# One table of 4 KB rows and one gather per slot for the routed experts of a graph network

### What is the reference?

```python
def sage_conv(h, W_l, b_l, W_r):
    aggr = segment_sum(h[src], dst, n) * inv_deg
    return aggr @ W_l + b_l + h @ W_r
for e in range(4):
    h = x
    for l in range(2):
        h = relu(sage_conv(h, Wl[e, l], bl[e, l], Wr[e, l]))
    expert_outs.append(h)
sel = take_along_axis(stack(expert_outs, axis=1), top_i[:, :, None], axis=1)
out = sum(sel * top_v[:, :, None], axis=1)
```

### What was edited?

The two tables become one, `expert_rows`, of rows of 4 KB: a row's first half is the hidden row, its second half the aggregate row. The stores write 2 KB pieces into either half. Each slot has one indirect gather of 4 KB rows in place of two of 2 KB; it waits for the aggregate rows of the experts that the slot may hold and for the aggregate transposes of the slot before, and the transposes of both halves wait for it.

```diff
-        h_rows = nc.dram_tensor("h_rows", [NE * NP, D], F32)
-        agg_rows = nc.dram_tensor("agg_rows", [NE * NP, D], F32)
+        expert_rows = nc.dram_tensor("expert_rows", [NE * NP, 2 * D], F32)
...
             def store_h(m):
                 sp.wait_ge(ex_h_ready, m + 1)
-                sp.dma_start(h_rows[m * P:(m + 1) * P, :], h_nodes[:, m % 2]).then_inc(h_stored[m % 2], 16)
+                sp.dma_start(expert_rows[m * P:(m + 1) * P, 0:D], h_nodes[:, m % 2]).then_inc(h_stored[m % 2], 16)

             def store_agg(m):
                 sp.wait_ge(aggregate_scaled, SC_EX + m + 1)
-                sp.dma_start(agg_rows[m * P:(m + 1) * P, :], agg_nodes[:, m % 2]).then_inc(agg_stored[m % 2], 16)
+                sp.dma_start(expert_rows[m * P:(m + 1) * P, D:2 * D], agg_nodes[:, m % 2]).then_inc(agg_stored[m % 2], 16)
...
             for s_ in range(SLOTS):
                 upto = min(s_, NE - 1) + 1
-                need(g, hidden_rows_transposed, s_)
-                g.indirect_dma_start(slot_gathered[:, 0], None, h_rows[:, :],
-                                     bass.IndirectOffsetOnAxis(ap=slot_records[:, s_, 0:1], axis=0)).then_inc(slot_gathered_h, 16)
                 for i in (0, 1):
                     g.wait_ge(agg_stored[i], 16 * upto * NT // 2)
                 need(g, slot_agg_transposed, s_)
-                g.indirect_dma_start(slot_gathered[:, 1], None, agg_rows[0:upto * NP, :],
-                                     bass.IndirectOffsetOnAxis(ap=slot_records[:, s_, 0:1], axis=0)).then_inc(slot_gathered_agg, 16)
+                g.indirect_dma_start(slot_gathered[:].rearrange("p a f -> p (a f)"), None, expert_rows[0:upto * NP, :],
+                                     bass.IndirectOffsetOnAxis(ap=slot_records[:, s_, 0:1], axis=0)).then_inc(slot_rows_gathered, 16)
                 if s_ >= 4:
                     slot_scatter(s_ - 4)
...
             def slot_transpose(s_):
-                pe.wait_ge(slot_gathered_h, 16 * (s_ + 1))
+                pe.wait_ge(slot_rows_gathered, 16 * (s_ + 1))
                 need(pe, hidden_split, s_ - 1)
...
                 last.then_inc(hidden_rows_transposed, 1)
-                pe.wait_ge(slot_gathered_agg, 16 * (s_ + 1))
                 need(pe, slot_agg_split, s_ - 1)
```

More of the change, by code:

```diff
@@ L523, in build @@
         slot_rows_loaded = sem("slot_rows_loaded")
-        slot_gathered_h = sem("slot_gathered_h")
-        slot_gathered_agg = sem("slot_gathered_agg")
+        slot_rows_gathered = sem("slot_rows_gathered")
         slot_agg_transposed = sem("slot_agg_transposed")
```

### What did one profiled run look like?

How to read it: one execution, slowest core, us unless ns; L and a number is a source line. 1 busy time by engine, 2 the same in 40 slices (tenths; PEclk the granted TensorE clock), 3 DMA queues, 4 the chain that set the end, 5 groups by cost and what they waited for, 6 DMA issues and landing times.

```text
span 1446.2 us, 18911 instructions
## 1 busy us (share of the span) xinstructions
PE 1353.1 (94%) x6325; PEld 1074.7 (74%) x6325; DVE 875.9 (61%) x1458; ACT 531.3 (37%) x899; POOL 420.7 (29%) x562
## 2 busy tenths in 40 slices
PE   6889999999999999999996899499999979999996
PEld 4658887888888888878885688376666758778884
DVE  7767634624625326333333739689999956996555
ACT  7761313332333223333222522155555532332220
POOL 1001100201244102124442403476666622432111
PEclk9999899999999999999998999799999989999998
DMA  3011102433434433753543601589999831100111
GB/s 119 1 53 51 73 29 69 137 138 109 149 115 138 147 118 132 261 196 122 154 138 118 213 0 74 186 299 323 313 305 311 300 119 32 44 22 22 45 44 51
DMA packets 78963, 190.60 MB, mean 132 GB/s; under 512 B 11426, under 2 KB 11938, under 8 KB 76194
## 3 DMA queue, kind: packets, MB, share of 16 engines
q1 hardware_dynamic: 60160, 130.22, 26.1%
q0 software_dynamic: 18720, 59.30, 12.3%
HBM read 141.42 MB, written 48.06 MB: 131 GB/s over the span
## 4 chain that ended last, share of the span: by engine, by line
PE 68%; DVE 15%; DMA 6%; issue 4%; ACT 4%; POOL 2%; SPq 1%; DVEq 0%; ACTq 0%; POOLq 0%
PE banks L2155 13%; PE banks L2131 8%; PE banks L2133 8%; PE banks L2132 8%; PE banks L2119 3%; PE banks L2079 3%; PE banks L2197 3%; PE banks L2199 2%; PE banks L2198 2%; DMA w_raw<-in_w_dram 2%; PE banks L1990 2%; PE banks L2278 2%; PE banks L2281 1%; PE banks L2223 1%; PE banks L2282 1%
## 5 line engine op out<-in xcount | busy, mean ns | idle before, releaser
L2155 PE MATMUL banks<-h_split,adj_src_dst 128*128 128x512 f32 x800 | 182.5, 389 | 0.0
L2155 PEld LDWEIGHTS banks<-h_split,adj_src_dst 128*128 128x128 f32 x800 | 150.1, 188 | 31.0
L2131 PE MATMUL banks<-w_first,x_agg_split 128*128 128x512 f32 x400 | 156.7, 392 | 1.1 <-DVE x_agg_split L1512 1.0
L2132 PE MATMUL banks<-w_first,x_agg_split 128*128 128x512 f32 x400 | 155.7, 389 | 0.0
L2133 PE MATMUL banks<-w_first,x_agg_split 128*128 128x512 f32 x400 | 155.7, 389 | 0.0
L820 POOL TENSOR_TENSOR edge_attr_ahead_split<-edge_attr_ahead,edge_attr_ahead_split 128x512 fp32r<-128x512 f32 x40 | 51.6, 1290 | 312.4 <-ACT edge_attr_ahead_split L1101 312.3
L2131 PE MATMUL banks<-w_hi,split 128*128 128x512 f32 x312 | 128.5, 412 | 6.5 <-DVE split L1852 5.0
L2132 PE MATMUL banks<-w_lo,split 128*128 128x512 f32 x312 | 124.0, 397 | 0.0
L2133 PE MATMUL banks<-w_hi,split 128*128 128x512 f32 x312 | 123.9, 397 | 0.0
L1217 ACT ACTIVATE messages<-banks 128x512 fp32r<-128x512 f32 x118 | 70.6, 598 | 67.3 <-DVE banks L1812 67.2
L2300 PE MATMUL banks<-w_edge_split,edge_attr_split 128*128 128x512 f32 x157 | 77.9, 496 | 10.5 <-DMA edge_attr_split<-edge_attr_low 10.5
(11 more groups left out here) (304 smaller groups left out, 3027.8 us busy)
## 6 DMA issues: line engine op xcount, KB each, us to landing
edge_attr_ahead<-in_edge_attr_dram SPq DMA_DIRECT2D x40, 256.0 KB, 2.9
h_rows<-h_nodes SPq DMA_DIRECT2D x40, 256.0 KB, 2.0
edge_attr_low<-edge_attr_ahead_split SPq DMA_DIRECT2D x40, 256.0 KB, 2.5
agg_rows<-agg_nodes SPq DMA_DIRECT2D x40, 256.0 KB, 2.0
edge_attr_raw<-in_edge_attr_dram SPq DMA_DIRECT2D x40, 256.0 KB, 5.5
edge_attr_split<-edge_attr_low SPq DMA_DIRECT2D x40, 256.0 KB, 4.5
w_stage<-in_w_dram SPq DMA_DIRECT2D x9, 1024.0 KB, 5.1
w_routed_raw<-in_w_dram SPq DMA_DIRECT2D x8, 1024.0 KB, 6.9
```

Of the source, the lines that this page charges most:

```text
L2131: nc.tensor.matmul(out, xh[:, c], wh[:, k, :], start=start and k == 0, stop=False)
L2132: nc.tensor.matmul(out, xh[:, c], wl[:, k, :], start=False, stop=False)
L2155: last = nc.tensor.matmul(psum_bank[2 + m % 2], adj_src_dst[:, k, n * P:(n + 1) * P], h_split[:, half, k], start=k == 0 and half == 0, sto ...
```

### What were the times without the change?

| | |
|---|---|
| time, median of 3 runs | 1447.02 us (1443.26 to 1450.46) |
| time of the profiled execution | 1447.9 us |
| its span | 1446.2 us |
| TensorE busy | 1353.1 us (94%) |
| VectorE busy | 875.9 us (61%) |
| ScalarE busy | 531.3 us (37%) |
| GpSimd busy | 420.7 us (29%) |
| TensorE's share of the chain that ended last | 68% |
| DMA's share of that chain | 6% |

### What was expected?

The prediction took dense TensorE, about 6.3 us a slot, as the bound; the single gather would land some 0.6 us early, so nothing was added: 1447.5 us, no change, with a range of 1442 to 1458.

### What happened to the run time?

New time over old: 1.0035, so close to no change.

| | before | after |
|---|---|---|
| time, median of 20 runs | 1447.26 us | 1452.98 us |
| ratio, 95% interval | | 1.0035 (1.0024 to 1.0046) |
| span of the profiled execution | 1446.2 us | 1453.2 us |
| GpSimd busy | 420.7 us | 396.8 us |
| TensorE busy | 1353.1 us | 1357.0 us |

The changed kernel is slower by 0.35%, about 5.1 us (0.0035 x 1447.26; the two medians differ by 5.7 us). The two spans differ by 7.0 us, but not in the slots alone: the first slot's transposes begin at 614.74 us before and at 618.91 us after, 4.2 us later, and what follows the last slot's transposes is 2.5 us shorter. In all the profiles of this study that start lies anywhere between 611.95 and 619.96 us, whichever way the rows lie. So the slots are compared by stretches inside a profile, from the first transposes of one slot to those of another.

A forecast was written before the change was run, and what follows sets the result against it.

The forecast's parts named there:

- That GpSimd's work and a descriptor issue are saved: On GpSimd's queue in each routed slot: one gather saves one descriptor issue of 0.95 us and its gap of 0.30.
- The start of the gather, at 0.3 us behind the aggregate transposes,: In a routed slot: both groups of transposes end at 691.50, so the one 512 KB gather starts near 691.8.
- The second 256 KB, estimated at 0.8 us,: In the single gather: the added half adds 0.8 us to the 3.6 us landing, so it lands at about 696.2.
- the forecast slack of 0.6 us: In a routed slot: the single gather lands at about 696.2, some 0.6 us before TensorE wants it at 696.80.
- Slack is spent, not TensorE time: In the routed second layer's slots: the later landing uses up slack, about 1.0 us before and 0.6 after, without delaying TensorE.
- in the few slots that already wait the stall changes by a few tenths each way: In slots where TensorE already waits: same bytes move, stalls change by a few tenths; removable waits total near 1 to 2 us.
- The stores keep their 2 KB pieces and stay off the path: In the stores of rows to the table: pieces stay 2 KB and the stores stay off the path; no time charged.
- The strongest way to slower: In 21 slots: doubled gather lands at 5.5 us, 0.5 us late, 10 us in all, 1457 us; slower by over 0.5%: 0.18.

### Why was the prediction right and wrong?

The time of 1452.98 us lies within the range of 1442 to 1458 us, and the change is within 0.5% as forecast. But the likeliest case was no change at all, and the kernel lost 0.35% (0.24 to 0.46%), some 5 us. That the time lies inside the range is owed in part to luck: its upper end, 1458, reaches past the 1457 us of another way to lose, a gather late in 21 slots, which did not come.

**The main cause.** One gather into a tile with one buffer can start only when both halves are free and must land before the first of them is read. In an undisturbed slot it lands about 0.2 us ahead of TensorE, where the aggregate gather before had about 1 us, so a small disturbance of the DMA engines becomes a wait of TensorE. In the late slots, 4 to 22, the kernel took 118.45 us in place of 116.48. With a second output tile alone they took 117.41 us, and with a second tile to gather into beside it 114.60, and the kernel's ratio to the one before fell from 1.0018 to 0.9995. In the slots 2 to 4, where the last three loads of expert weights run, it took 17.96 us in place of 14.64; with slot 3 alone put back to two gathers they took 16.21 us, and the ratio was 1.0015 in place of 1.0035.

The single gather is not all of it. With the table of 4 KB rows kept and all slots put back to two gathers the ratio was 1.0016 (1.0004 to 1.0029). By these ratios a little over half of the loss, 0.19% or some 2.7 us, goes with the single gather, and the rest, 0.16% or some 2.3 us, with the table; the intervals are wide, and the split is rough.

**That GpSimd's work and a descriptor issue are saved** was right and worth nothing: GpSimd's busy time fell by 23.9 us, and TensorE did not wait for it.

**The start of the gather, at 0.3 us behind the aggregate transposes,** was too early: it was 0.78 us.

**The second 256 KB, estimated at 0.8 us,** was right: the median gather takes 4.3 us to land, where the aggregate gather took 3.5 to 3.6, so 0.7 to 0.8 more. So it was the late start that took the forecast slack of 0.6 us down to 0.2. The Trainium skill, "DMA: Bandwidth & Descriptors", Anatomy of one DMA — SWDGE (gpsimd) path, gives 2.0 us plus the bytes at 436 GB/s for a DMA of GpSimd, an estimate of 0.6 us for 256 KB more; the trace, with 0.7 to 0.8, nearly agrees, though the whole landings of 3.6 and 4.3 us lie about 1 us above that formula's 2.6 and 3.2.

**"Slack is spent, not TensorE time"** is the step that failed, together with the next: that in the few slots that already wait the stall changes by a few tenths each way. An undisturbed slot was reckoned and the slots with other traffic were waved through. At slot 3 the wait grew from 1.31 us (0.38 and 0.93) to 3.37, and the granted clock fell to 0.50 behind it. From the aggregate transposes of slot 3 to slot 4 it then took 7.19 us in place of 6.19, but what the clock has in this is not shown: with slot 3 in two gathers this took 7.45 us at a clock of 1.00, as TensorE waited 1.23 us for VectorE there. Without the last three weight loads the two kernels are 0.27 us apart from slot 2 to slot 4.

**"The stores keep their 2 KB pieces and stay off the path"** was wrong in its second half, as far as the runs reach. With one table of 4 KB rows and two gathers a slot as before, the kernel took 1.0016 times as long (1.0004 to 1.0029), and the slots 2 to 4 took 16.82 us. While the last weight loads began, the DMA engines moved 242 to 287 GB/s in each of the five kernels with 4 KB rows and these loads and 360 to 389 in the three with 2 KB rows, one tensor of 2 KB rows among them, and the longest of these loads landed in 9.2 to 10.5 us in place of 7.6 to 7.9. The gather of slot 3 lands when this load does: in the changed kernel at 651.4 us behind the load's 651.1, in the kernel before, the hidden half, at 644.2 behind 644.0. So the later load is a part of TensorE's longer wait. That the pitch goes with the low rate is shown. Whether the stores of the aggregate rows cause it, and why, is open, and its share in time is rough: the intervals of the two layouts with two gathers overlap (1.0004 to 1.0029 with 4 KB rows, 0.9979 to 1.0017 with one tensor of 2 KB rows).

**The strongest way to slower,** a gather that lands 0.5 us late in 21 slots, did not come: it lands in time in most slots, and the loss sits in a few.

A second theory fell on the way. The late slots' profile names the scatter, ScalarE and VectorE as TensorE's releasers, and a second output tile takes that wait away. But the changed kernel went from 118.45 to 117.41 us only, since the gather's wait stood right behind it. The kernel with two gathers went from 116.48 to 114.33 us, of which the tile's share is not shown, as another kernel with two gathers took 114.36 us without the tile.

### What carries over to other kernels?

Before two transfers are merged, reckon when each half's buffer becomes free and when each half is wanted: the merged one starts at the later of the first and is due at the earlier of the second. Do this for the slots in which other loads run, not for the quiet one, and look whether TensorE's clock fell behind a wait. If the merge is wanted, give it a second buffer first. Here that took its loss in the late slots away and gained nothing over two gathers (0.9995 and 0.9991 of the time before, both with the second output tile).

### What did the runs show of the hardware?

TensorE waits of 0.38 and 0.93 us in one slot left the granted clock at 1.00, and so did a wait of 1.78 us with one of 1.23 us 3.9 us behind it. Waits of 1.82 and 0.29 us and of 0.42 and 1.50 us, each pair in one slot 0.7 us apart, and single waits of 2.52, 2.74 and 3.37 us were each followed by 0.50. So a stall near 2 us may or may not cost the clock.

While 1 MB weight loads began right behind a store, rows of 2 KB written at a pitch of 4 KB went with 242 to 287 GB/s where rows of 2 KB side by side had 360 to 389, with the DMA engines' share at 0.85 to 1.11 and at 0.95 to 0.99; the stores themselves, in quiet stretches, landed in 2.0 us with either layout.
